# Graph attention heads: the inverse softmax sums take another way to the partitions, and TensorE's steps another order

## What was changed

The inverse sums go by a DMA from SBUF to a line of 512 numbers in HBM, and by a second one from there to all 128 partitions; the sync engine issues both, the second after the first has landed. VectorE multiplies the mixed sums straight from PSUM by these rows. The diagonals, the spreading matmuls and ScalarE's copy of the sums are gone. `w_now` and `o_norm` have two buffers. In each step TensorE makes the scores first and the transposes second; the mixing, before one quarter in each step, is two quarters in every second step.

```diff
-                USES = 7
-                SPREAD, CAT = (0, 4), (1, 5)
-                U, PROJ = (2, 3), 6
+                USES = 5
+                CAT, U, PROJ = (0, 3), (1, 2), 4
...
-                def spread(pe, p, at, half):
-
-                    pe.wait_ge(diag_ok, 2 * p + half + 1)
-                    pe.wait_ge(misc_used, at + SPREAD[half] + 1)
-                    for k in range(2):
-                        ins = nc.tensor.matmul(misc[:], ones_r[:], diag[:, k].rearrange("p j n -> p (j n)"),
-                                               start=(k == 0), stop=(k == 1))
-                    ins.then_inc(misc_ok, 1)
-
-                def head_out(pe, p, at, half):
+                def head_out(pe, slot, p, at, half):
                     pe.wait_ge(w_ok, p + 1)
+                    pe.wait_ge(att.av_used, 2 * p + half + 1)
                     pe.wait_ge(misc_used, at + CAT[half] + 1)
-                    nc.tensor.matmul(misc[:], w_now[:, 0:HID], o_norm[:], start=True, stop=True).then_inc(misc_ok, 1)
+                    nc.tensor.matmul(misc[:], w_now[:, slot, 0:HID], o_norm[:, half], start=True, stop=True)\
+                        .then_inc(misc_ok, 1)
...
+                def spread(sp, slot, half, inverted, used, count):
+
+                    wait_apart(sp, att.rinv_ok, inverted)
+                    wait_apart(sp, att.av_used, used)
+                    sp.dma_start(rinv_line[half].rearrange("(j n) -> n j", j=4),
+                                 att.rinv[:, slot, 4 * half:4 * half + 4],
+                                 allow_slow_non_contiguous=True).then_inc(line_ok[half], 16)
+                    wait_apart(sp, line_ok[half], 16 * count)
+                    sp.dma_start(rinv_rows[:, half], rinv_line[half].partition_broadcast(P)).then_inc(rows_ok[half], 16)
+
+                @block.sync
+                def _(sp):
...
+                    with sp.Fori(0, PASSES // 2) as i:
+                        for s in range(2):
+                            p = 2 * i + s
+                            spread(sp, 1 - s, 1, 2 * p + 1, 2 * p + 1, p + 1)
+                            spread(sp, s, 0, 2 * p + 2, 2 * p + 1, p + 1)
...
                                 for j in range(T):
                                     g = T * p + j
-                                    att.turn(pe, j, g)
                                     if j < 5:
                                         att.scores(pe, s, xx, j + 3, g + 3)
                                     else:
                                         att.scores(pe, 1 - s, xx_next, j - 5, g + 3)
-                                    if j < 4:
-                                        att.mix_values(pe, 1 - s, 1, j, 2 * p, T * p - 1)
-                                    else:
-                                        if j == 4:
-                                            pe.wait_ge(values_ok, p + 1)
-                                        att.mix_values(pe, s, 0, j - 4, 2 * p + 1, T * p + 3)
-                                    if j in SPREAD:
-                                        spread(pe, p, at, j // 4)
-                                    elif j in CAT:
-                                        head_out(pe, p, at, j // 4)
-                                    elif j in U:
-                                        make_u(pe, at + j, j - 2, xx_next, p + 2)
-                                    elif j == 7:
-                                        project(pe, p, at, w_now[:, HID + 2:])
+                                    att.turn(pe, j, g)
+                                    for quarter in (j % 4 - 1, j % 4) if j % 2 else ():
+                                        if j < 4:
+                                            att.mix_values(pe, 1 - s, 1, quarter, 2 * p, T * p - 1)
+                                        else:
+                                            if quarter == 0:
+                                                pe.wait_ge(values_ok, p + 1)
+                                            att.mix_values(pe, s, 0, quarter, 2 * p + 1, T * p + 3)
+                                    if j in (0, 5):
+                                        head_out(pe, 1 - s, p, at, j // 5)
+                                    elif j in (2, 3):
+                                        make_u(pe, at + U[j - 2], j - 2, xx_next, p + 2)
+                                    if j == 7:
+                                        project(pe, p, at, w_now[:, 1 - s, HID + 2:])
...
-                def keep_sum(a, n):
-
-                    a.wait_ge(att.av_ok, n + 2)
-                    nc.scalar.activation(o_raw[:], att.o_ps[:], ACT.Copy).then_inc(att.av_used, 1)
...
-                def make_diag(pool, slot, half, steps):
...
-                def normalise(v, p, use, half):
-                    v.wait_ge(att.av_used, 2 * p + half + 1)
-                    v.wait_ge(misc_ok, use + 1)
-                    nc.vector.tensor_tensor(o_norm[:], o_raw[:], misc[:], ALU.mult).then_inc(misc_used, 1)
+                def normalise(v, p, half):
+
+                    v.wait_ge(att.av_ok, 2 * p + half + 1)
+                    v.wait_ge(rows_ok[half], 16 * p + (16 if half else 1))
+                    nc.vector.tensor_tensor(o_norm[:, half], att.o_ps[:], rinv_rows[:, half], ALU.mult)\
+                        .then_inc(att.av_used, 1)
...
-                                    if j == 4:
-                                        normalise(v, p, at + SPREAD[0], 0)
+                                    if j in (3, 7):
+                                        normalise(v, p, j // 7)
                                     if j in (6, 7):
                                         u_low(v, 2 * p + j - 3, 1 - s, j - 6)
-                                    if j == 8:
-                                        normalise(v, p, at + SPREAD[1], 1)
```

More of the change, by code:

```diff
@@ L964, in heads @@
                 m_now = sb("m_now", [P, P], F32R, ctx=ctx)
-                w_now = sb("w_now", [P, HID + 2 + O], ctx=ctx)
+                w_now = sb("w_now", [P, 2, HID + 2 + O], ctx=ctx)
                 cat = sb("cat", [P, N], ctx=ctx)
[L967 to L971, removed]
+                o_norm = sb("o_norm", [P, 2, HN], ctx=ctx)
+                rinv_rows = sb("rinv_rows", [P, 2, HN], ctx=ctx)
+                rinv_line = nc.dram_tensor("rinv_line", (2, HN), F32, kind="Internal").ap()
                 positive = sb("positive", [P, HN], ctx=ctx)
                 part = sb("part", [P, HN], ctx=ctx)
[L974 to L977, removed]
+                (batch_ok, values_ok, m_ok, w_ok, xx_high, u_high, cat_ok, proj_ok, zeroed) = sems(
+                    ctx, "batch_ok", "values_ok", "m_ok", "w_ok", "xx_high", "u_high", "cat_ok",
+                    "proj_ok", "zeroed_h")
+                line_ok = sems(ctx, "line_ok0", "line_ok1")
+                rows_ok = sems(ctx, "rows_ok0", "rows_ok1")
                 block = ctx.enter_context(nc.Block())
@@ L1037, in project @@
                     ins.then_inc(misc_ok, 1)
+                def spread(sp, slot, half, inverted, used, count):
[8 more added lines that the diff above has]
+                def _(sp):
+                    sp.wait_ge(att.start_ok, 5)
+                    sp.wait_ge(zeroed, 2)
+                    with sp.Fori(0, PASSES // 2) as i:
[3 more added lines that the diff above has]
+                            spread(sp, s, 0, 2 * p + 2, 2 * p + 1, p + 1)
+                    p = PASSES
+                    spread(sp, 1, 1, 2 * p + 1, 2 * p + 1, p + 1)
+                    sp.wait_ge(rows_ok[0], 16 * p + 1)
+                    sp.wait_ge(rows_ok[1], 16 * p + 16)
                 @block.tensor
@@ L1081, in _ @@
                     for half in range(2):
-                        spread(pe, p, at + 2 * half - SPREAD[half], half)
-                        head_out(pe, p, at + 1 + 2 * half - CAT[half], half)
-                    project(pe, p, at + 4 - PROJ, w_now[:, HID + 2:])
+                        head_out(pe, 1, p, at + half - CAT[half], half)
+                    project(pe, p, at + 2 - PROJ, w_now[:, 1, HID + 2:])
                 def u_part(a, use, slot, k):
@@ L1089, in u_part, with add_bias @@
                     nc.scalar.activation(att.u[:, slot, halves(k)], misc[:], ACT.Copy, scale=-1.0).then_inc(u_high, 1)
-                def keep_sum(a, n):
-                    a.wait_ge(att.av_ok, n + 2)
-                    nc.scalar.activation(o_raw[:], att.o_ps[:], ACT.Copy).then_inc(att.av_used, 1)
-                def add_bias(a, p, use, half):
+                def add_bias(a, slot, p, use, half):
                     if half:
@@ L1100, in add_bias @@
                     a.wait_ge(misc_ok, use + 1)
-                    nc.scalar.activation(cat[:, halves(half)], misc[:], ACT.Identity, bias=w_now[:, HID:HID + 1],
+                    nc.scalar.activation(cat[:, halves(half)], misc[:], ACT.Identity, bias=w_now[:, slot, HID:HID + 1],
                                          scale=SLOPE)
```

(33 more changed lines are left out.)

## The program it belongs to

```python
def gat_layer(x, graph, W, b):
    h = x @ W
    s = jnp.einsum('bnd,bmd->bnm', h, h) * graph
    s = jnp.where(s == 0.0, NEG_INF, s)
    a = jax.nn.softmax(s, axis=2)
    return jnp.einsum('bnm,bmd->bnd', a, h) + b
heads = jax.vmap(lambda W, b: gat_layer(flow_x, graph, W, b))(Wh, bh)
H, B, N, D = heads.shape
cat = jnp.moveaxis(heads, 0, 2).reshape(B, N, H * D)
x = jax.nn.leaky_relu(cat, negative_slope=0.01)
out = gat_layer(x, graph, W_out, b_out)
```

## Where the time went without the edit

| | before |
|---|---|
| median of 3 runs | 2913.27 us (2910.2 to 2915.85) |
| profiled execution | 2909.11 us, its span 2907.0 us |
| TensorE busy (matmul) | 2639.0 us, 91% |
| VectorE busy | 2372.0 us, 82% |
| ScalarE busy | 1923.5 us, 66% |
| GpSimd busy | 874.7 us, 30% |
| mean TensorE clock granted, share of full speed | 0.964 |

### Profiler output for the unedited kernel

How to read it: one execution, slowest core, us unless ns; L and a number is a source line. 1 busy time by engine, 2 the same in 40 slices (tenths; PEclk the granted TensorE clock), 3 DMA queues, 4 the chain that set the end, 5 groups by cost and what they waited for, 6 DMA issues and landing times. The chain is left out here.

```text
span 2907.0 us, 45246 instructions
## 1 busy us (share of the span) xinstructions
PE 2639.0 (91%) x13002; PEld 1585.2 (55%) x13002; DVE 2372.0 (82%) x3670; ACT 1923.5 (66%) x3422; POOL 874.7 (30%) x907
## 2 busy tenths in 40 slices
PE   5989956899899999999989999999998998899588
PEld 4855535455555555555545555555555554555377
DVE  4267765799899899989989989998998996899822
ACT  4321142588788778878878878887887886677543
POOL 1000010444444344444434444443444444000100
PEclk9989978899999999999999999999999998899899
DMA  4000000000000000000000000000000000000001
GB/s 104 0 15 0 0 0 0 1 0 0 0 0 0 0 0 0 0 0 0 0 0 0 0 0 0 0 0 0 0 0 0 0 0 0 1 0 0 0 0 29
DMA packets 26301, 11.05 MB, mean 4 GB/s; under 512 B 23704, under 2 KB 25248, under 8 KB 26272
## 3 DMA queue, kind: packets, MB, share of 16 engines
q1 hardware_dynamic: 26272, 10.69, 1.6%
HBM read 8.59 MB, written 2.10 MB: 4 GB/s over the span
## 5 line engine op out<-in xcount | busy, mean ns | idle before, releaser
L937 ACT ACTIVATE scoreh<-scoreh,lowh 128x1024 f32<-128x1024 f32 x513 | 590.4, 1151 | 265.6 <-DVE lowh L924 257.3
L914 DVE TENSOR_TENSOR scoreh<-s_psh,adjs 128x1024 f32<-128x1024 f32 x514 | 627.0, 1220 | 99.6 <-PE s_psh L884 94.8
L924 DVE CUSTOM_DVE_ANT_0 scoreh<-scoreh,zeroh 128x1024 f32<-128x1024 f32 x513 | 689.3, 1344 | 0.0
L894 PEld LDWEIGHTS turnedh<-ident,scoreh 128*128 128x128 f32 x4096 | 469.7, 141 | 260.0 <-ACT prob_th L947 183.3
L894 PE MATMUL turnedh<-ident,scoreh 128*128 128x128 f32 x4096 | 544.3, 276 | 49.0 <-ACT prob_th L947 49.0
L904 PE MATMUL o_psh<-prob_th,valuesh 128*64 128x512 f32 x2064 | 557.8, 619 | 0.0
L947 ACT ACTIVATE prob_th<-turnedh 128x512 f32<-128x512 f32 x1024 | 546.0, 584 | 0.0
L883 PE MATMUL s_psh<-xx_hh,uh 128*128 (+1 forms) x1030 | 452.6, 439 | 1.4 <-DVE uh L1243 1.4
L884 PE MATMUL s_psh<-xx_lh,uh 128*128 (+1 forms) x1030 | 407.5, 396 | 0.0
L919 DVE TENSOR_SCALAR zeroh<-scoreh 128x1024 f32<-128x1024 f32 x514 | 363.9, 708 | 0.1
L1167 POOL TENSOR_TENSOR diag<-ident,rinv_split 128x512 fp32r<-128x512 f32 x260 | 272.8, 1071 | 18.6
(11 more groups left out here) (202 smaller groups left out, 3920.3 us busy)
## 6 DMA issues: line engine op xcount, KB each, us to landing
adjs<-in_adj SPq DMA_DIRECT2D x8, 512.0 KB, 7.2
res<-in_x SPq DMA_DIRECT2D x8, 256.0 KB, 4.9
out<-res SPq DMA_DIRECT2D x8, 256.0 KB, 2.6
w_heads<-in_L_gnn_Wh SPq DMA_DIRECT2D x2, 256.0 KB
w_rows<-in_L_gnn_weight SPq DMA_DIRECT2D x1, 512.0 KB, 4.8
w_rows<-in_L_gnn_weight SPq DMA_DIRECT2D x2, 256.0 KB, 5.6
wh_rows<-in_L_gnn_Wh SPq DMA_DIRECT2D x1, 256.0 KB
w_heads<-in_L_gnn_W_out SPq DMA_DIRECT2D x1, 256.0 KB
```

The lines of the kernel that those rows point to most:

```text
L894: ins = nc.tensor.transpose(self.turned[k][:, m * P:(m + 1) * P], self.score[:, j % 4, c:c + P], ident[:])
L914: nc.vector.tensor_tensor(self.score[:, j % 4, :], self.s_ps[j % 2][:], adjs[:, j, :], ALU.mult)\
L924: nc.vector.tensor_tensor_reduce(self.score[:, j % 4, :], self.score[:, j % 4, :], self.zero[:, j % 2, :], 1.0, 3.0e38, ALU.add, ALU.min, ...
L937: nc.scalar.activation(self.score[:, j % 4, :], self.score[:, j % 4, :], ACT.Exp, scale=-1.0, bias=self.low[:, slot, j:j + 1], accum_out=s ...
```

## A guess before measuring

The prediction took TensorE to set the pace in the heads stage, with VectorE close behind. It added 73 us for the spread and 38 us from stall and mask to 111 us less, about 2802 us, between 2745 and 2865.

## Timing with the edit

Change in run time: +0.3%.

The changed kernel took 2918.61 us (median of 14 runs, 2910.33 to 2925.42) beside 2910.59 us for the kernel before on the same chips (14 runs): a ratio of 1.003, 95% interval 1.0019 to 1.0041. It is slower by 0.3%, where 111 us (3.8%) less had been forecast. The profiled execution has a span of 2920.8 us.

A forecast was written before the change was run, and what follows sets the result against it.

The forecast's parts named there:

- two should fit in 10 us: Chain of two dependent DMAs for the spread sums: priced by a 256 KB load landing 4.9 us after issue.
- four steps of the old pace: Time the DMA chain has: one half starts after the other is scaled, four steps (about 15 us) before use.
- The way to slower that was named: DMA chain VectorE waits for: single-element writes making it 18 us lose 3 us per pass, near 3000 us; slower 0.09.
- taking the spread off TensorE: Heads stage, TensorE: one spread costs 0.57 us, two per pass 1.14 us, 64 passes 73 us.
- mixing in pairs: TensorE's mixing in the heads stage: moves work without removing it, so nothing was counted for it.
- the scores going first: Scores ahead of transposes give ScalarE more time; of 0.82 us stall and mask's 1.0 us, 0.6 us back, 38 us.
- VectorE's part: VectorE's mask without GpSimd's diagonals: up to 1.0 us per pass, counted with the stall in the 38 us.
- the 128 ns hoped for: VectorE's mask: mean 1348 ns, against 1.22 us where no diagonal ran beside it.

## Afterwards

### Why the prediction was wrong

**What decided the time: rows that arrive late.** The change does shorten a pass, and rows of inverse sums that come too late took the gain away. VectorE waited 108.3 us for them over the span. 14 us of it fell at the drained end of the stage, where the kernel before waits 10 us for other things; the other 94 us fell inside the passes. The long waits come where the sync engine issues the first half's write of 512 single numbers while the second half's rows are under way, though not in every such pass. When one added wait kept that write back until the rows were in, and nothing else was changed, the time fell from 2918.61 to 2819.75 us, the row transfers landed in at most 5.0 us where they had taken up to 11.4, and no wait inside the stage was over 0.7 us. So the collision of these two transfers is the main cause of the measured outcome. It holds back the completion and not the data: in the late transfers too, the last packet had moved within 4.8 us of the issue.

**The step that failed: "two should fit in 10 us".** VectorE waits for a chain of two DMAs, a write of the inverse sums to HBM and a read of them to all partitions, and the prediction priced both by a 256 KB load that landed in 4.9 us. For the read that was right (4.8 us in the median). For the write it was not: 2 KB in 512 single numbers took about 8 us with nothing beside it and 8.7 us in the median in front of the rows that VectorE waits for, while the same 2 KB in 128 pieces of 16 bytes took 1.4 us. So the chain was 13.5 us long in the good passes, and nothing was put down for the other half's write, issued into its second link, which made it up to 20 us. A transfer of few bytes was taken for a short one. The Trainium skill says in "DMA: Bandwidth & Descriptors", under "Measured", of loads issued from GpSimd that transfers under 64 KB are "descriptor-dominated"; the trace agrees for this store from the sync engine, with about 8 us against 1.4 us for the same bytes.

**The time the chain has was taken too long.** The prediction gave it four steps of the old pace, about 15 us. With the added wait, in passes in which VectorE does not wait for rows, it is 13.2 us from the issue of the write to the use of the rows: the better the rest of the change worked, the less time the chain had. At about 8.5 us for the write and 5 us for the rows, nothing was left for a collision.

**The way to slower that was named is the one that came, in part.** The prediction named single-number writes that make the chain 18 us long as the strongest way to slower, gave slower 9 in 100 and the same 4 in 100, and priced it near 3000 us with every pass late. The chain was 18 to 20 us in the worst passes and 13.5 us in the good ones, so the loss came near the size of the gain and the time ended 0.3% above the kernel before, far nearer to the same than to 3000 us. That gain and loss all but cancel is chance.

**The size of the gain was nearly right, its source was not.** 111 us were forecast. With the second half made to wait for no rows, its inverse sums left out of the result, the kernel took 2809.81 us, 101 us below the kernel before, and a pass went from 29.0 to 27.2 us; with the added wait and nothing left out it was 91 us. That the sizes agree is partly luck. The prediction drew 73 us from taking the spread off TensorE, nothing from mixing in pairs, and only a share of 38 us from the scores going first. With the DMA path and TensorE's old order the kernel took 2981.4 us, and even the passes without late rows took 28.9 us, almost no gain: TensorE now waits for VectorE to free the bank of the sums, 0.6 us in such a pass and 108.0 us over the span. With the new order alone, on the kernel before, passes took 28.5 to 28.7 us and the kernel 2888.26 us, though TensorE had no less to do. Alone, then, the two parts shorten a pass by 0.1 and by about 0.4 us; together they bring it to 27.2 us, 1.8 us less. A sum that gives the larger share to the spread on TensorE alone could not show this.

**VectorE's part held.** The mask's mean fell from 1348 to 1273 ns once the diagonals were gone. It is a part of the 128 ns hoped for: masks beside GpSimd's work on `cat` still took 1.41 us in the mean, those beside nothing 1.22 us. With the late rows cured by the added wait, VectorE is busy 942 us of 1000 (916 before), and it seems to set the pace: where each of the two scalings of a pass took 0.4 us longer, for a strided read, the pass was 0.4 us longer. "SBUF — State Buffer" of the Trainium skill states under "Who interferes with whom" that a VectorE instruction with two SBUF inputs contends with a GpSimd one that reads SBUF; the trace before agrees, with a mask of 1.91 us at 1498.94, overlapping the diagonals, against 1.22 us without them.

```profile
1498.72 3.02 POOL L1167 TENSOR_TENSOR diag<-ident,rinv_split 128x512 fp32r<-128x512 f32 x2
1498.94 1.91 DVE L924 CUSTOM_DVE_ANT_0 scoreh<-scoreh,zeroh 128x1024 f32<-128x1024 f32 x1
```

What stays open: why the rows count as landed 2.4 to 6.7 us after their last packet in every third pass and at once in most of the others, with the two issues lying about 1 us apart in both; and what, beside the 0.6 us of TensorE's wait, makes the passes of the old order longer.

### What to carry to other kernels

When a small value moves by DMA, count its pieces and not its bytes, and look for a layout in which each partition sends one piece, if the reader can afford the stride. A chain of DMAs that an in-order engine waits for needs slack at the pace hoped for, not at the old one, and a transfer that nobody is waiting for should not be issued into its last link: one wait on the issuing engine was worth 99 us here. Where two engines are both near full, price a change by the slower of them after the change, and do not add the gains of both. When a transfer lands late, see first when its data moved: here they were in time, and only the completion was late.

### What was not expected of the hardware

A write of 512 single numbers to HBM takes about 8 us with no other transfer under way and 7.7 to 12.8 us beside one, where the 256 KB read that follows it takes 4.8 us in the median. A DMA issued about 1 us after another from the same engine can more than double the landing time of the one ahead of it: up to 11.4 us with the write behind it, at most 5.0 us where the write is held back, though its last packet has moved within 4.8 us in either. And VectorE's multiply reading one operand with a stride of 16 bytes took 1084 ns against 676 ns with unit stride.
